# The mean's transpose moves in front of the scores, and ScalarE issues the store of x2

### What is the reference?

```python
# x (32, 112, 512), ctx (32, 375, 512), 8 experts of 512 x 512
def attn(h, memory, mask):
    scores = einsum('bsd,bmd->bsm', h, memory) / sqrt(D)
    scores = where(mask[:, None, :], scores, -1e30)
    readout = einsum('bsm,bmd->bsd', softmax(scores), memory)
    return where(any(mask, -1)[:, None, None], readout, 0)
def ffn(x, Wg, W, b):
    probs = softmax(einsum('bsh,he->bse', x, Wg))
    combine = one_hot(argmax(probs), E) * probs
    y = einsum('bsh,ehd->bsed', x, W) + b
    return einsum('bsed,bse->bsd', y, combine)
x = x + tanh(g_xattn[0]) * attn(layernorm(x), ctx, mask)
x = x + tanh(g_ffn[0]) * ffn(layernorm(x), Wg, W, b)
```

### Which lines change?

The mean of a batch goes into columns behind the scores (from column MG = 384) of the score bank that is free at that time, and its transpose is issued before the scores of the batch ahead of it. VectorE computes xc before the first two low parts in place of behind them. The store of x2 is issued by ScalarE, between choice_weights and turned_weights, and no longer by SyncE. Waits that the shared bank needed are gone.

```diff
-        mean_ps = small_ps[:, 0:S]
+        def mean_ps(j):
+            return score_ps[(j.at + 1) % 2][:, MG:MG + S]
 ...
 # SyncE
-            def keep(i):
-                sp.wait_ge(x2_ok, i.times(1, 1))
-                sp.dma_start(mid[bass.ds(i.times(S), S), :], x2[:, i.slot(8), :]).then_inc(mid_st[i.slot(8)], 16)
 ...
-                if n.at_least(1):
-                    keep(n.plus(-1))
 ...
 # ScalarE
+            def keep(i):
+                act.wait_ge(x2_ok, i.times(1, 1))
+                act.dma_start(mid[bass.ds(i.times(S), S), :], x2[:, i.slot(8), :]).then_inc(mid_st[i.slot(8)], 16)
 ...
                 if i.plus(-2).within(B):
                     choice_weights(i.plus(-2))
+                if i.plus(-1).within(B):
+                    keep(i.plus(-1))
                 if i.within(B):
                     turned_weights(i)
 ...
+            keep(Count(B - 3))
             normal(Count(0))
 ...
             choice_weights(Count(B - 3))
+            keep(Count(B - 2))
             turned_weights(Count(B - 1))
 ...
             choice_weights(Count(B - 2))
+            keep(Count(B - 1))
             normal(Count(2))
 ...
 # VectorE
                 dve.wait_ge(rank_mm, j.times(1, 1))
-                dve.wait_ge(mean_mm, min(j.at + 5, B))
 ...
                 if soon.within(B):
+                    centre(soon)
                     low_part(soon, 0)
                     low_part(soon, 1)
-                    centre(soon)
 ...
 # TensorE
             def turn_mean(j):
                 pe.wait_ge(mv1_ok, j.times(1, 1))
-                if j.at_least(5):
-                    pe.wait_ge(posm_ok, j.times(1, -4))
-                if j.at_least(1):
-                    pe.wait_ge(xc_ok, j.times(1))
-                else:
-                    pe.wait_ge(wg_ok, 1)
-                pe.transpose(mean_ps, ...)
+                if j.at_least(3):
+                    pe.wait_ge(pr_ok, j.times(1, -2))
+                    pe.wait_ge(xc_ok, j.times(1, -1))
+                pe.transpose(mean_ps(j), ...)
 ... # ranks
-                pe.wait_ge(xc_ok, min(j.at + 4, B))
 ... # batch
+                if turned.within(B):
+                    turn_mean(turned)
                 if scored.within(B):
                     scores(scored)
 ...
                 if i.plus(-2).within(B):
                     ranks(i.plus(-2))
-                if turned.within(B):
-                    turn_mean(turned)
                 if now.within(B):
                     read_out(now, 0)
```

More of the change, by code:

```diff
@@ L143, in build @@
     WARM, WARM_MORE = 40, 6
-    assert M == MC * MP and MP <= P and KC * S + E <= 512 and REGION >= N + P and B % TURN == 0 and S < P
+    assert M == MC * MP and MP <= P and KC * S + E <= 512 and MG + S <= 512 and REGION >= N + P and B % TURN == 0 and S < P
     assert TAIL + TURN == B and TURN < EARLY < 2 * TURN < TILES
@@ L461, in _ @@
             next_turned(Count(B - 5))
-            keep(Count(B - 6))
             load_list(Count(0))
@@ L472, in _ @@
             next_turned(Count(B - 4))
-            keep(Count(B - 5))
             next_w(Count(B - 4))
@@ L479, in _ @@
                 load_bias(e)
-            keep(Count(B - 4))
             next_w(Count(B - 3))
@@ L486, in _ @@
                 load_bias(e)
-            keep(Count(B - 3))
             sp.wait_ge(read_mm, B - 1)
@@ L490, in _ @@
                 load_bias(e)
-            keep(Count(B - 2))
-            keep(Count(B - 1))
             for t in range(7, EARLY):
@@ L1125, in centre @@
                 dve.tensor_tensor(xc[:, :, 0:S], xT_sb[:, j.slot(2), :].rearrange("p (k s) -> p k s", k=KC),
-                                  mean_ps.rearrange("p (k s) -> p k s", k=1).to_broadcast([P, KC, S]), ALU.subtract
+                                  mean_ps(j).rearrange("p (k s) -> p k s", k=1).to_broadcast([P, KC, S]), ALU.subtract
                                   ).then_inc(xc_ok, 1)
@@ L1191, in turn_mean @@
                 pe.wait_ge(mv1_ok, j.times(1, 1))
-                if j.at_least(5):
-                    pe.wait_ge(posm_ok, j.times(1, -4))
-                if j.at_least(1):
-                    pe.wait_ge(xc_ok, j.times(1))
-                else:
-                    pe.wait_ge(wg_ok, 1)
-                pe.transpose(mean_ps, mv1[:, j.slot(2), 0:1].to_broadcast([S, P]), ident[0:S, 0:S]).then_inc(mean_mm, 1)
+                if j.at_least(3):
+                    pe.wait_ge(pr_ok, j.times(1, -2))
+                    pe.wait_ge(xc_ok, j.times(1, -1))
+                pe.transpose(mean_ps(j), mv1[:, j.slot(2), 0:1].to_broadcast([S, P]), ident[0:S, 0:S]).then_inc(mean_mm, 1)
             def scores(j):
```

### What did one profiled run look like?

One profiled execution on the slowest core, in us unless ns is written; L12 is line 12 of the kernel. 1 busy time (PEld: TensorE's weight loads), 2 busy tenths in 40 slices (PEclk: granted clock), 3 DMA queues, 4 the chain that ended last, 5 costly groups with the idle time before them and its releaser, 6 DMA issues.

```text
span 376.8 us, 8336 instructions
## 1 busy us (share of the span) xinstructions
PE 353.0 (94%) x1956; PEld 286.8 (76%) x1957; DVE 295.4 (78%) x1055; ACT 199.4 (53%) x488; POOL 244.2 (65%) x451
## 2 busy tenths in 40 slices
PE   7689999999999999999999999898899999999970
PEld 6578878878878878888877878776688888888860
DVE  3357898898888988988979998787987777777650
ACT  2256667667667667667665766734433444444400
POOL 5136767767767767777775777867756666666330
PEclk9889999999999999999999999999999999999995
DMA  8987998998999999999997979964756544444300
GB/s 210 261 249 195 259 236 245 256 243 239 230 252 255 232 250 251 251 240 249 244 238 213 236 210 127 277 159 124 197 151 183 154 146 149 128 152 137 130 22 0
DMA packets 36066, 75.17 MB, mean 200 GB/s; under 512 B 11090, under 2 KB 15702, under 8 KB 36024
## 3 DMA queue, kind: packets, MB, share of 16 engines
q1 hardware_dynamic: 29208, 58.08, 59.9%
q0 software_dynamic: 6624, 16.58, 14.7%
q10 hardware_dynamic: 192, 0.03, 0.1%
HBM read 59.40 MB, written 17.10 MB: 203 GB/s over the span
## 4 chain that ended last, share of the span: by engine, by line
PE 77%; DVE 7%; DMA 5%; issue 4%; POOL 3%; ACT 1%; POOLq 0%; SPq 0%; DVEq 0%
PE ctx_ps L1185 10%; PE read_both L1251 9%; PE read_both L1252 9%; PE score_ps L1286 8%; PE score_ps L1288 8%; PE score_ps L1287 8%; PE score_ps L1214 5%; PE score_ps L1209 5%; PE score_ps L1211 4%; PE score_ps L1210 4%; PE ctx_ps L1272 4%; DMA x_sb<-mid_rows,take 3%; PE prob_ps L1223 2%; DMA ctx_sb<-in_ctx 2%; PE score_ps L1215 1%
## 5 line engine op out<-in xcount | busy, mean ns | idle before, releaser
L1027 DVE TENSOR_TENSOR ctxT_lo<-ctx_ps,ctxT_hi 128x375 fp32r<-128x375 f32 x95 | 48.7, 540 | 21.0 <-ACT ctxT_hi L688 20.8
L1251 PE MATMUL read_both<-ctx_sb,turned 125*112 125x264 f32 x192 | 59.5, 392 | 0.8 <-DVE lg L890 0.8
L1185 PE MATMUL ctx_ps<-ident,ctx_sb 125*128 125x125 f32 x378 | 57.0, 281 | 2.8 <-DVE ctxT_lo L1027 1.5
L549 POOL TENSOR_TENSOR xnT_lo<-xc,xnT_hi 128x336 fp32r<-128x336 f32 x32 | 28.7, 898 | 47.7 <-ACT xnT_hi L747 47.7
L1286 PE MATMUL score_ps<-w_hi,ctxT_hi 128*128 x140 | 58.1, 415 | 1.1 <-DVE ctxT_lo L967 1.1
L658 POOL DMA_INDIRECT out_rows<-ctx_sb,put x35 | 35.4, 1011 | 35.8 <-DVE take L952 18.0
L1252 PE MATMUL read_both<-ctx_sb,turned 125*112 125x256 f32 x192 | 57.1, 379 | 0.0
L712 ACT ACTIVATE ctxT_hi<-ctx_ps 128x512 fp32r<-128x512 f32 x35 | 20.9, 598 | 66.0 <-PE ctx_ps L1272 66.0
L1288 PE MATMUL score_ps<-w_lo,ctxT_hi 128*128 x140 | 55.3, 395 | 0.0
L1287 PE MATMUL score_ps<-w_hi,ctxT_lo 128*128 x140 | 55.2, 394 | 0.0
L1185 PEld LDWEIGHTS ctx_ps<-ident,ctx_sb 125*128 125x128 f32 x378 | 41.4, 143 | 15.9 <-DVE ctxT_lo L1027 8.0
(11 more groups left out here) (146 smaller groups left out, 807.9 us busy)
## 6 DMA issues: line engine op xcount, KB each, us to landing
ctx_sb<-in_ctx SPq DMA_DIRECT2D x32, 682.5 KB
w_raw<-in_L_ffn_W SPq DMA_DIRECT2D x32, 256.0 KB, 4.3
x_sb<-in_x SPq DMA_DIRECT2D x32, 224.0 KB, 5.9
rn<-in_x_turned SPq DMA_DIRECT2D x32, 224.0 KB, 5.9
mid_rows<-x_sb SPq DMA_DIRECT2D x32, 224.0 KB, 6.0
ctx_sb<-in_ctx SPq DMA_DIRECT2D x32, 79.2 KB
ctx_sb<-in_L_ffn_b SPq DMA_DIRECT2D x8, 256.0 KB, 5.7
li<-token_list SPq DMA_DIRECT2D x35, 2.0 KB, 2.2
```

Source lines behind the costliest of these rows:

```text
L1027: dve.tensor_tensor(ctxT_lo[:, k, 0:M], ctx_ps(j, k)[:, 0:M], ctxT_hi[:, k, 0:M].bitcast(F32), ALU.subtract).then_inc(ctxT_ok, 1)
L1185: last = pe.transpose(ctx_ps(j, k)[:, c * MP:(c + 1) * MP], ctx_sb[0:MP, MC * j.slot(4) + c, E + k * P:E + (k + 1) * P], ident[0:MP, 0:MP])
L1251: pe.matmul(read_a, weight, values[:, 0:E + HALF], start=(c == 0), stop=(c == MC - 1))
```

### How long did it take before?

| | |
|---|---|
| Median of 3 runs | 377.49 us (376.82 to 378.29) |
| The profiled execution: its own time | 378.51 us |
| The profiled execution: span in the trace | 376.8 us |
| TensorE matmul busy | 353.0 us, 94% |
| VectorE busy | 295.4 us, 78% |
| GpSimd busy | 244.2 us, 65% |
| ScalarE busy | 199.4 us, 53% |
| Bytes moved by DMA | 75.17 MB, mean 200 GB/s |

### What happened to the run time?

Run time went up by 2.4%.

The changed kernel took 387.03 us (median of 4 runs, 383.33 to 388.56), the kernel before 377.15 us (median of 4, 376.50 to 378.29). The ratio of the two means is 1.0244, with a 95% interval of 1.0165 to 1.0323: the change made the kernel slower, and whether by more or by less than 2% four runs of each do not settle. The profiled execution after took 386.39 us, its span is 384.6 us against 376.8.

What follows compares the result with a forecast made beforehand. It took TensorE, 40.00 of 40 us busy, to bound the batches; 0.13 + 0.17 - 0.09 = 0.21 us a batch, times 29 batches, gave 6 us more. Forecast 383.2 us, range 377.5 to 388.

Steps and rivals of the forecast that it cites:

- the sum behind the forecast: Per batch on TensorE: 0.13 + 0.17 - 0.09 = 0.21 us more, times 29 batches, 6 us.
- the way to the other side: TensorE absorbs later low parts, mean's old place returns 0.15 us, scores 0.09: 375.5 us; faster by over 0.5% given 0.13.
- The store costs next to nothing: Store's issue, about 0.43 us, is nearly free in ScalarE's 0.61 us idle; on SyncE nothing waited for it.
- The mean's old place gives nothing back: Ahead of the read-out, removing the mean's 0.15 us gains nothing: the read-out must wait for ScalarE's copy into ctx_sb.
- The new place adds 0.13 us: The mean's transpose, put in front of the scores on TensorE, adds about 0.13 us a batch.
- the scores win back 0.09: With xnT_hi and xnT_lo over a microsecond earlier, the first score matmul gives back about 0.09 us.
- Both low parts come 0.17 us later: On VectorE xc, 0.61 us, goes first, delaying the first two low parts about 0.17 us, on TensorE's path.
- VectorE ends its later work 0.1 us earlier: VectorE's later work, with mv1, ends some 0.1 us earlier, just in time for the mean's new place.
- The same loss in every batch: Each of 29 batches was priced alike, at 0.21 us more.
- The tiles behind are untouched: The tiles after the batches were claimed to be unaffected by the change; no time was added for them.

### Why was the prediction right on the time and wrong on its steps?

The forecast was 383.2 us, in a range of 377.5 to 388, and slower; measured were 387.03 us. The direction and the range held. The main cause of the outcome is the move of the mean ahead of the scores together with xc ahead of the low parts: with these alone the kernel took 384.70 us against 376.81 (ratio 1.0210, interval 1.0098 to 1.0322), and with the store alone 376.55 us (ratio 1.0011). But the sum behind the forecast, 0.21 us in each of 29 batches, was not how the time was lost. That its 6 us came near the measured 9.9 us is luck in good part: the batches gave 3.6 to 3.7 us in the traces, less than the sum has, and the rest lies outside its terms. (The arithmetic is loose too: 6 us on the 377.49 us known at the time are 383.5 us; and for the way to the other side, 0.13 less 0.15 less 0.09 us in 29 batches give 374.3 us, not 375.5.)

*The store costs next to nothing.* Right for the store alone (376.55 against 376.81 us).

*The mean's old place gives nothing back, as the read-out waits for ScalarE's copy anyway.* Right: after the change the first read-out weights still load 0.05 us behind that copy's end (160.89 against 160.84 us), and the 0.15 us of the mean has become part of the read-out's wait in the chain.

*The new place adds 0.13 us, and the scores win back 0.09.* Nearly: the chain of work that ended last has 0.10 us for the mean, and the first score matmul fell from 0.26 to 0.18 us.

*Both low parts come 0.17 us later.* This is the step that failed. It was worked out as the end of nbias, VectorE's instruction ahead of xc, plus xc's full 0.61 us (160.30 and 0.61 make 160.91 us, which would be 0.14 us later and not 0.17). From nbias's start to the first low part's start, though, the distance was 0.68 us before (160.09 to 160.77) and is 0.71 after. The next instruction of VectorE starts before the recorded end of the one ahead: xc to the low part is 0.53 us where 0.62 are recorded, nbias to xc 0.18 where 0.21 are. So in a plain batch (one in which VectorE has not also to make the tile map, the table from which the second stage takes its tiles) the term is 0.03 us, and TensorE's six transposes that wait for the second low part grew by as much, from 0.82 to 0.85 us. The batch grew by 0.05 to 0.07 us, not by 0.21. Over 20 batches it is 0.08 us each (with the mean and xc alone 144.07 instead of 142.45 us), as two of them grew by 0.37 and 0.21 us.

The Trainium skill, Perfetto Trace Analysis, "Per-instruction lifecycle: what the profiler-reported window actually captures", says that a VectorE record ends with the acknowledgement of its writes, while the next instruction may begin its prefetch when the engine is done executing. The 0.09 us by which a record overlaps the next here agree with that.

*VectorE ends its later work 0.1 us earlier.* Right in a plain batch, but as the difference of two larger terms that the prediction did not have. Counted from nbias's start, posm, the first instruction behind xc and the low parts, now comes 1.63 us behind it where it came 2.13 us, as xc fills VectorE's former wait: 0.5 us earlier. The add into acc then gives 0.4 us of that back, so that the statistics behind it start 2.56 us behind nbias (163.13 us) instead of 2.66 (162.75 us). The cause of the second term: with xc first, GpSimd starts xnT_lo 1.46 us behind nbias (at 162.03 us) instead of 2.80, and there it runs beside the add. The add is recorded with 0.61 to 0.64 us in 22 of 29 batches; it was 0.21. That this comes from the overlap, and not from the add's new place, is borne out on both sides. In the changed kernel there is one batch in which xnT_lo starts just behind the add, and w_lo ends 0.12 us behind the add's start:

```profile
222.20 1.28 POOL L521 TENSOR_TENSOR w_lo<-w_raw,w_hi 128x512 fp32r<-128x512 f32 x1
...
223.36 0.20 DVE L933 SCALAR_TENSOR_TENSOR acc<-key,kmax,acc 112x8 bf16<-112x8 f32 x1
223.43 0.90 POOL L539 TENSOR_TENSOR xnT_lo<-xc,xnT_hi 128x336 fp32r<-128x336 f32 x1
```

There the add takes 0.20 us in its new place. And in the kernel before there is one late batch in which the add starts well inside another of GpSimd's instructions, w_lo:

```profile
234.69 1.27 POOL L531 TENSOR_TENSOR w_lo<-w_raw,w_hi 128x512 fp32r<-128x512 f32 x1
...
235.46 0.52 DVE L935 SCALAR_TENSOR_TENSOR acc<-key,kmax,acc 112x8 bf16<-112x8 f32 x1
```

There the add takes 0.52 us in its old place and ends at 235.98, 0.02 us behind w_lo's end. The Trainium skill, SBUF — State Buffer, "SBUF: two separate sides", says that VectorE and GpSimd share a port pair as an exclusive lock: a VectorE operation with two SBUF inputs waits out a GpSimd instruction that reads SBUF and came first. By that rule the add, which reads key and acc from SBUF, cannot be done before GpSimd's instruction is, and both traces agree: it ends 0.02 us behind it.

*The same loss in every batch.* Wrong in place too. In most plain batches VectorE has slack, and TensorE hides the 0.4 us. The slack is small, though. In one plain batch GpSimd is late: xnT_lo starts together with the add, where it otherwise starts 0.3 us ahead of it, and the add takes 0.90 us:

```profile
97.27 0.89 POOL L539 TENSOR_TENSOR xnT_lo<-xc,xnT_hi 128x336 fp32r<-128x336 f32 x1
...
97.29 0.90 DVE L933 SCALAR_TENSOR_TENSOR acc<-key,kmax,acc 112x8 bf16<-112x8 f32 x1
```

There the chain goes from the add through VectorE to the mean in its new place, which takes 0.31 us instead of 0.10, and from scores to scores the batch takes 7.46 us instead of 7.12:

```profile
97.37 0.06 DVE acc L933
97.43 0.68 issue
...
99.41 0.18 DVE mv L825
...
99.64 0.31 PE score_ps L1193
```

So the add's length does reach TensorE once it is long enough. And in the batches in which VectorE also makes the tile map, the chain of waits runs through VectorE alone, and nothing hides it. The chain of one such batch before:

```profile
212.86 0.32 issue
213.18 0.61 DVE xc L1125
213.79 0.08 DVE posm L931
...
213.94 0.06 DVE acc L935
214.00 0.14 DVE pos_f L940
...
214.33 0.60 DVE st L817
```

and after:

```profile
213.80 0.62 DVE xc L1123
214.42 0.91 DVE ctxT_lo L1025 x2
215.34 0.07 DVE posm L929
...
215.48 0.06 DVE acc L933
215.54 0.59 issue
216.13 0.15 DVE pos_f L938
...
216.47 0.60 DVE st L816
```

The 0.59 us of issue behind the add (time in which the profile shows VectorE waiting for nothing) is the add's extra length, 0.81 us recorded in this batch: from posm to the statistics st it is 1.13 us where it was 0.54. From one batch's residual to the next this batch takes 7.96 us (210.80 to 218.76) instead of 7.36 (209.31 to 216.67), so the add accounts for all of its 0.60 us. In the batch that first reads the counts the order counts instead: with xc's 0.54 us ahead of the low parts TensorE waits 1.7 us for a low part where it waited 1.1. Batches 25 to 31 lost 2.0 us together with the mean and xc alone, and 2.1 us with the whole change.

*The tiles behind are untouched.* From first to last product they are, but the way there was not in the profiled execution of the whole change. Its last scores came 2.9 us late, its first product 8.3 us late (257.00 against 248.71 us). The gather of the first tile's rows took 10.09 us there; 7.67 before. TensorE waited for it and then ran for six microseconds at about half the clock. The stretches around it after (us, busy us of TensorE, its weight loads, VectorE, ScalarE, GpSimd; granted clock, DMA share, GB/s):

```profile
240.00:246.00 6.00, 3.23 (x18) 2.71 (x18) 3.14 (x14) 2.03 (x6) 4.51 (x8) 0.91 0.93 256
246.00:252.00 6.00, 6.00 (x20) 4.61 (x19) 2.57 (x13) 2.86 (x9) 3.47 (x4) 0.52 0.21 78
```

and the chain through them:

```profile
234.61 10.09 DMA x_sb<-mid_rows,take
...
245.59 1.11 PE ctx_ps L1266 x4
...
247.86 0.85 PE read_both L1246 x2
248.72 0.88 PE read_both L1245 x2
```

A pair of read-out matmuls takes 0.85 to 0.88 us here and 0.43 to 0.45 us in the plain batches: the granted clock is 0.52 of full speed, near 1.2 GHz in place of 2.4. This is 5.4 us of this execution's 7.8. The others are 1.6 us in batches 5 to 25 and 2.1 us in batches 25 to 31, less 0.8 us up to batch 5 and 0.4 us in the tiles. Why this gather took longer is open. It did not happen in the profiled execution with the mean and xc alone (the longest gather took 6.8 us, and from the last scores to the first product it is 8.6 us, before 9.4), nor with the store alone (6.1 and 9.3 us). So no trace tells whether it comes from the two halves together or from chance, as only one execution of each kernel has one. The granted clocks of the other runs fit a lower clock in more of them: over a whole run the mean is 0.975 with the whole change and 0.973 with the mean and xc alone, and 0.983 in the kernel before. Yet at equal clock (0.986) the changed kernel still took 383.33 us against 376.13 and 376.28 us, about 7 us more. Of these the traces place 3.7 us in the batches; where the remaining 3 lie in such a run is not shown.

### What carries over to other kernels?

When an instruction is put ahead of another in one engine's order, price it by the distance from start to start in the trace, not by its recorded duration. When an engine off the critical path is given its input earlier, look up what the other engines do at its new time: here GpSimd's subtraction came to run beside a small add of VectorE, and the add took three times as long. And price a change apart in the stages with another limit: a delay that the full TensorE hides in most batches is paid in full in the few in which VectorE sets the pace.

### What did the runs show of the hardware that was not expected?

- An add on 112x8 elements on VectorE took 0.61 to 0.64 us when it started about 0.3 us into a GpSimd tensor operation of 0.90 us, and 0.21 us without one; it ended 0.02 us behind GpSimd's instruction. Started 0.12 us ahead of the end of one, it took 0.20 us. Within the same GpSimd operation posm (one input in PSUM) and linv (one input) kept their 0.15 us.
- ScalarE issued a 224 KB store in 0.31 us, SyncE in about 0.43 us, and a second queue for it left the time as it was (ratio 1.0011, interval 0.9966 to 1.0056).
- After a wait of 2.8 us for gathered rows TensorE's granted clock was 0.52 for the next 6 us, at full work.
